# A wait for each pair of indirect DMAs in the scatters and gathers of a routed expert layer

### What does this kernel compute?

```python
def _L0_ffn_ref(x, router_W, router_b, ln_g, ln_b, W1, b1, W2, b2):   # E = 8, K = 2
    logits = x @ router_W + router_b
    w, idx = jax.lax.top_k(logits, K)
    w = jax.nn.softmax(w, axis=-1)
    gates = jnp.einsum('bske,bsk->bse', jax.nn.one_hot(idx, E, dtype=x.dtype), w)
    ...
    xhat = (x - mu) * jax.lax.rsqrt(var + EPS)
    h = xhat[:, :, None, :] * ln_g + ln_b
    a = jax.nn.gelu(jnp.einsum('bseh,ehf->bsef', h, W1) + b1, approximate=False)
    y = jnp.einsum('bsef,efh->bseh', a, W2) + b2
    y = y + x[:, :, None, :]
    return jnp.einsum('bseh,bse->bsh', y, gates)

x = x + jnp.tanh(g_xattn[0]) * _L0_xattn_ref(_layernorm(x), ctx_1024, ...)
x = x + jnp.tanh(g_ffn[0]) * _L0_ffn_ref(_layernorm(x), ...)
x = x + jnp.tanh(g_xattn[1]) * _L1_xattn_ref(_layernorm(x), ctx_1024, ctx_1024, ...)
x = x + jnp.tanh(g_ffn[1]) * _L1_ffn_ref(_layernorm(x), ...)
```

### Which lines change?

In `scatter(b)` and `gather(b)` the loop over t issues two indirect DMAs for each of the four blocks. Before, GpSimd waited once, after all eight, for all landings. Now it waits at the end of each turn of the loop for the landing of all that it has issued. The transfers, their order and the semaphores' final values are the same.

```diff
@@ scatter(b)
                             out=xs_dram, in_=xh[b % 2][:, t, :], in_offset=None,
                             out_offset=bass.IndirectOffsetOnAxis(ap=rowI[:, k, b, t:t + 1], axis=0),
                         ).then_inc(scattered[b], 16)
-                pool.wait_ge(scattered[b], 16 * 2 * T)
+                    pool.wait_ge(scattered[b], 16 * 2 * (t + 1))
@@ gather(b)
                             out=dst[:, at + t, :], in_=y_dram[b // BH], out_offset=None,
                             in_offset=bass.IndirectOffsetOnAxis(ap=getI[:, k, T * b + t:T * b + t + 1], axis=0),
                         ).then_inc(gathered[b] if b else first_gathered[t], 16)
-                for done in [gathered[b]] if b else first_gathered:
-                    pool.wait_ge(done, 16 * 2 * (T if b else 1))
+                    if b:
+                        pool.wait_ge(gathered[b], 16 * 2 * (t + 1))
+                    else:
+                        pool.wait_ge(first_gathered[t], 16 * 2)
```

### Where does the old version spend its time?

How to read it: one execution, slowest core, us unless ns; L and a number is a source line. 1 busy time by engine, 2 the same in 40 slices (tenths; PEclk the granted TensorE clock), 3 DMA queues, 4 the chain that set the end, 5 groups by cost and what they waited for, 6 DMA issues and landing times.

```text
span 492.8 us, 8605 instructions
## 1 busy us (share of the span) xinstructions
PE 390.6 (79%) x2823; PEld 292.2 (59%) x2823; DVE 318.1 (65%) x989; ACT 230.9 (47%) x503; POOL 207.3 (42%) x226
## 2 busy tenths in 40 slices
PE   0598899478686697788987997887893977769897
PEld 0466476355454396787886895464562555456776
DVE  4498225878677858877677685369669363864632
ACT  1343716348153544344544775856553354316132
POOL 7871522323605015246264535766523332344233
PEclk9875869699579979999999997988886898979899
DMA  5999100000101102122232113010000000000001
GB/s 157 329 399 417 46 1 1 1 1 0 44 0 45 29 15 82 44 71 81 76 92 82 48 45 86 12 44 0 2 1 0 2 1 0 1 1 21 15 7 44
DMA packets 34152, 28.91 MB, mean 59 GB/s; under 512 B 6672, under 2 KB 30013, under 8 KB 34109
## 3 DMA queue, kind: packets, MB, share of 16 engines
q1 hardware_dynamic: 31247, 24.00, 15.1%
q0 software_dynamic: 2048, 4.20, 2.8%
q10 hardware_dynamic: 814, 0.17, 0.2%
HBM read 12.63 MB, written 15.73 MB: 58 GB/s over the span
## 4 chain that ended last, share of the span: by engine, by line
DVE 41%; PE 39%; issue 8%; ACT 6%; DVEq 2%; DMA 2%; ACTq 1%; SPq 0%; POOL 0%; POOLq 0%
PE ps L803 30%; DVE mpad L1330 5%; PE ps L898 3%; DVE xn L1247 3%; PE ps L903 2%; DVE rs L1231 2%; DVE st6w L1241 2%; DVE rt L1230 2%; DVE rt L1229 2%; DVE Pr L1580 2%; DVEq L1566 2%; DVE xa L1247 1%; PE ps L838 1%; DVE Pr L1573 1%; PE ps L932 1%
## 5 line engine op out<-in xcount | busy, mean ns | idle before, releaser
L650 ACT ACTIVATE Pr<-ps 128x512 f32<-128x512 f32 x96 | 53.4, 594 | 72.4 <-PE ps L803 71.9
L803 PE MATMUL ps<-Z,K 128*128 128x512 f32 (+1 forms) x216 | 77.5, 460 | 6.8 <-DVE w L1524 3.2
L764 ACT ACTIVATE Pr<-ps,wcur 128x128 f32<-128x128 f32 x184 | 52.2, 369 | 59.5 <-PE ps L803 58.7
L1330 DVE TENSOR_REDUCE mpad<-ps 128x4 f32<-128x308 f32 x128 | 52.5, 470 | 42.3 <-PE ps L803 42.3
L460 POOL TENSOR_TENSOR Z<-qf,Z 32x512 fp32r<-32x512 f32 x32 | 41.7, 1303 | 59.9 <-ACT qf L629 57.8
L803 PE MATMUL ps<-K,Z 96*128 96x308 f32 x128 | 42.4, 416 | 27.8 <-DVE mpad L1330 20.1
L803 PEld LDWEIGHTS ps<-Z,K 128*128 128x128 f32 (+1 forms) x216 | 40.6, 204 | 21.5 <-issue 11.2
L803 PEld LDWEIGHTS ps<-K,Z 96*128 96x128 f32 x128 | 26.1, 224 | 42.4 <-DVE mpad L1330 28.5
L803 PE MATMUL ps<-Pr,wcur 128*128 128x128 f32 x368 | 50.6, 281 | 0.0
L1567 DVE COPY wcur<-w 128x1156 f32 x46 | 39.0, 849 | 17.9 <-issue 17.8
L803 PE MATMUL ps<-wcur,Pr 128*128 128x128 f32 x368 | 48.9, 276 | 0.7 <-ACT Pr L764 0.7
(11 more groups left out here) (217 smaller groups left out, 680.3 us busy)
## 6 DMA issues: line engine op xcount, KB each, us to landing
expert_rows<-yg SPq DMA_DIRECT2D x16, 576.0 KB, 6.8
w<-in_L_ffn_W SPq DMA_DIRECT2D x16, 256.0 KB, 5.4
Pr<-expert_rows SPq DMA_DIRECT2D x46, 64.0 KB, 1.8
expert_out<-Pr SPq DMA_DIRECT2D x46, 64.0 KB, 1.5
X<-in_x SPq DMA_DIRECT2D x4, 256.0 KB, 4.0
out<-X SPq DMA_DIRECT2D x3, 256.0 KB, 2.3
w<-in_L_ffn_b SPq DMA_DIRECT2D x1, 512.0 KB, 6.1
yg<-expert_out,getI POOLq DMA_INDIRECT x32, 2.5
```

The lines of the kernel that those rows point to most:

```text
L650: eng.activation(Pr[:, n % 2, g, :], ps[:, S0 + i % 2, :], ACT.Exp, scale=SCALE).then_inc(p_sb, 1)
L764: ins = eng.activation(hid[:, i % 2, c, :], ps[:, HB[p][i % 2], P * c:P * (c + 1)], ACT.Gelu, bias=wcur[:, i % 4, B1_AT + c:B1_AT + c + 1])
L803: return nc.tensor.matmul(o, w, x, start=start, stop=stop)
L1330: dve.tensor_reduce(mpad[:, t, at:at + HG], ps[:, F + j % 3, 0:KG].rearrange("p (h k) -> p h k", h=HG), AX.X, ALU.max).then_inc(mx_done, 1)
```

### How fast was the old version?

| what | value |
|---|---|
| time before, median of 3 runs | 494.42 us (494.24 to 497.63) |
| the profiled execution | 494.7 us, its span 492.8 us |
| busy, share of the span: TensorE matmuls | 390.6 us, 79% |
| VectorE | 318.1 us, 65% |
| ScalarE | 230.9 us, 47% |
| GpSimd | 207.3 us, 42% |
| chain that ended last, by engine | VectorE 41%, TensorE 39%, "issue" 8%, ScalarE 6%, DMA 2% |
| indirect gathers (L509), 32 | 32.5 us busy, 1015 ns each |
| indirect scatters (L469), 32 | 33.4 us busy, 1056 and 1029 ns each (two groups of 16) |

### What did the forecast say?

The prediction took GpSimd's new waits as mostly hidden, except where TensorE's maxima and VectorE wait for it: 4.2 + 0.3 + 1.2 + 0.5 = 6.2 us on 494.4 gives 500.6 us, range 497.4 to 503.8.

### What happened to the run time?

The edit cost 1.7% of the run time.

| | before | after |
|---|---|---|
| median of the timed runs, same chip | 494.87 us (492.76 to 498.37) | 504.56 us (499.08 to 508.88) |
| ratio, 95% interval | | 1.0169 (1.0126 to 1.0212) |
| the profiled execution, its span | 494.7 us, 492.8 us | 502.64 us, 500.8 us |
| TensorE matmuls / VectorE / GpSimd busy | 390.6 / 318.1 / 207.3 us | 395.2 / 319.8 / 207.7 us |

The change makes the kernel slower by 1.7%: 1.0169 x 494.42 = 502.8 us, 8.4 us more. Executions of one kernel spread by about 2% here, and the ratio leaves out those more than 1.5% above the fastest of the same kernel, so that it can be smaller than that of the plain medians (1.0196 here).

The account below looks back on a forecast made before the run.

Parts of the forecast that it names:

- gather of batch 3: Gather later by both delays, 8 to 9 us; its followers have slack up to the maxima at 340.84; put at 0.3 us.
- early calls: Scatters and gathers of batches 0 and 1: 1.2 us for batch 0, batch 1 mostly hidden, last scatter 0.5, other scatters nothing.
- The price of a wait: Each of three new waits between a call's four pairs costs GpSimd 1.3 us, up to 1.6; 3.9 to 4.8 us per call.
- The stall behind the gather of batch 2: TensorE's maxima wait for GpSimd's first lower-half subtraction of Q, slack 0.2 us; 3.7 to 4.6 us shows, say 4.2.
- VectorE's wait for the fourth block of batch 0: In the expert loop, batch 0's gather lands at 259.5 while VectorE reads the fourth block at 258.36: 1.2 us.
- the last scatter: Awaited by the second half's tile loads; put at 0.5 us, the other scatters at nothing.

### Why the forecast of 6.2 us held in direction and came out 2.2 us short

The change costs 1.7%, 8.4 us, which makes 502.8 us of 494.42; 6.2 us and 500.6 had been forecast, with 497.4 to 503.8 as the range (the plain median of the timed runs, 504.56 us, lies just above it). That the sum came this close is partly luck: it lacked 2.3 us for a slower clock and 1.3 us for the gather of batch 3, and held 1.7 us for early calls that cost nothing measurable.

**The main cause** is that GpSimd, held up by the new waits in the gather of batch 2, brings TensorE's next operand 4.37 us late, and TensorE stands still for it 4.94 us instead of 0.75. With the waits of the gathers of batches 2 and 3 alone the kernel took 1.0123 (1.0084 to 1.0162) of the time before; with the waits in the four scatters and the first two gathers alone 0.9971 (0.9917 to 1.0025). The two do not quite add up to the 1.0169 of the whole: some 3.7 us lies between, within the intervals. Behind the gather of batch 2 GpSimd has to make the lower part of the queries for TensorE's next row maxima. Its three waits between pairs add up to the 4.37 us, and TensorE idles until the first of those subtractions is done. That GpSimd's being late is enough to stop TensorE was shown without any wait between DMAs: with 4 us of useless fills behind the gather the same idle time appeared (4.71 us), and with 8 us of them it was 11.35 us and the kernel took 1.0226 (1.0184 to 1.0268) of the time before.

**The price of a wait** between two pairs was put at 1.3 to 1.6 us and measured 1.46 (4.37 / 3) in the gather of batch 2. The Trainium skill, on the page "DMA: Bandwidth & Descriptors", section "Anatomy of one DMA — SWDGE (gpsimd) path", gives such a DMA a fixed cost of about 2.0 us, most of it the receipt of the write; the trace agrees as far as it goes, with 2.5 us from the issue of a gather to its landing, 0.94 of them GpSimd's own.

**The stall behind the gather of batch 2** was put at 4.2 us, since GpSimd's first subtraction was ready only 0.2 us before the maxima that wait for it. From the first issue of that gather to the maxima it took 14.19 us before and 18.32 us after, 4.1 us more. This term held.

**What the stall does to the clock** was left out of the forecast, and this is its largest miss. In the 7.2 us behind the idle time TensorE ran at a granted clock of 0.53, where the same work had 1.00 before: 2.3 us more up to VectorE's next normalisation statistics (10.80 against 8.47). With the idle time filled with products of constants up to 0.76 us before the maxima, the first 4 us were back at 0.94 and 0.7 of the 2.3 us came back; the rest of that stretch fell to 0.58 nevertheless. That is one execution, the longest of its ten (507.35 us, median 499.25). In the times the same filling gave back more: the kernel took 1.0058 (1.0025 to 1.0090) of the time before instead of 1.0169, 5.5 us less, and with a shorter filling 1.0087 (1.0033 to 1.0140). So the idle time costs more than its own length, by 2.3 us in the traces and perhaps by more in the total; where the rest arises is not shown. The page "TensorE: Matmul & The Clock Gate" of the Trainium skill, section "Part 1: The HAM clock gate (the "warmup" mystery)", says that the clock of an idle array goes down to 1.2 GHz and that it comes back after sustained work; by that rule, the trace agrees, with 0.53 of full clock behind 4.94 us of idle time.

**The gather of batch 3** was put at 0.3 us, since its followers on GpSimd seemed to have slack, and it cost 1.6 us in the trace (21.68 against 20.09 from those statistics, of batch 2's rows, to VectorE's first reduction of batch 2's maxima). The times do not resolve it: with waits in the gathers of batches 2 and 3 the kernel took 1.0123 of the time before, with those of batch 2 alone 1.0141 (1.0045 to 1.0238). Slack was looked for only at TensorE's wait for GpSimd, which stayed at 1.30 us. The loss is on VectorE: GpSimd's keys and subtractions now run in one piece on top of the chain of 128x4 operations that makes the next norm. Here are both, first the changed kernel, then the one before:

```profile
343.66 2.70 POOL L442 TENSOR_TENSOR K<-kst,maskK 128x308 fp32r<-128x308 f32 x4 [1.53 <-DMA yg<-expert_out,getI]
...
343.86 0.54 DVE L1231 SCALAR_TENSOR_TENSOR rt<-rs 128x4 f32<-128x4 f32 x1
...
344.44 0.62 DVE L1232 TENSOR_TENSOR rt<-rt,ve 128x4 f32<-128x4 f32 x1
...
345.09 0.63 DVE L1233 SCALAR_TENSOR_TENSOR rs<-rt,rs 128x4 f32<-128x4 f32 x1
...
346.61 1.13 DVE L1233 SCALAR_TENSOR_TENSOR rs<-rt,rs 128x4 f32<-128x4 f32 x1
```

```profile
335.84 1.10 DVE L1229 SCALAR_TENSOR_TENSOR rt<-rs 128x4 f32<-128x4 f32 x1
...
336.98 0.16 DVE L1230 TENSOR_TENSOR rt<-rt,ve 128x4 f32<-128x4 f32 x1
```

An operation that takes 0.16 us alone takes 0.54 to 0.63 beside a key product (0.67 us each) and 1.1 beside a subtraction (1.3 us each). From the statistics to the start of the scaling VectorE needed 339.52 - 333.87 = 5.65 us before and 349.32 - 342.13 = 7.19 us after, 1.5 us more. With the waits in the gather of batch 2 alone, where the keys are out of the way of that chain, this piece was as long as before (20.20 against 20.09). The page "SBUF — State Buffer" of the Trainium skill, section "Summary: rules for kernel authors", says that a VectorE operation with two SBUF inputs and a GpSimd operation that reads SBUF block each other for a whole instruction; by that rule, the trace agrees, with the 0.16 us that became 0.54 to 1.13.

**The early calls** are the four scatters and the gathers of batches 0 and 1. VectorE's wait for the fourth block of batch 0 was put at 1.2 us and was 1.47 us in the changed kernel and 0.89 us where only the early calls waited; with those alone no time was lost that could be measured. The 0.5 us for the last scatter, which the loads of the second half's tiles wait for, did not show: in the changed kernel GpSimd began that scatter 0.86 us later than before (216.28 against 215.42), and the first gather, behind the tiles that wait for it, 0.43 us later (242.66 against 242.23); with the waits in the early calls alone the gather of batch 2 began no later than before (299.24 against 299.68).

**What was given back.** In the profiled execution the parts behind are 0.65 and 1.20 us shorter than before. The sum of its parts is 1.8 us (up to the gather of batch 2) + 4.13 + 2.33 + 1.59 - 0.65 - 1.20 = 8.0 us, the difference of the spans. The first and the last two terms are not pinned on the change: in eight profiled executions, of kernels with all, some or none of these waits, that gather began at 298.42 to 302.95 us, latest in one with no added wait ahead of it, and the last part took 135.71 to 140.05 us.

**What stays open.** Equal lateness of GpSimd did not give equal totals. With three waits in the gather of batch 2 alone the kernel took 1.0141 (1.0045 to 1.0238) of the time before; with as much in fills, long or tiny, 0.9986 (0.9922 to 1.0049) and 0.9994 (0.9954 to 1.0034), though TensorE's wait and the slow stretch behind it were the same. By the plain medians of all executions the gap is smaller, 6.7 us over the kernel before against 1.9 and 2.7 us. The profiled executions with fills had 6 us less in the work behind; the one with long fills had a granted clock of 1.00 in a piece that the kernel before and the changed one ran at 0.68. Whether the fills cause that course of the clock, or whether executions fall into one of a few courses and the single 4 us is hidden in their spread (492.04 to 501.06 us for the tiny fills), isn't settled. Nor is it excluded that the late landing of the gathered rows, which the fills leave at its old time, takes a part in the total of the waits. It isn't needed for a loss: twice the delay, in fills alone, was not hidden (1.0226). So the local cost is shown; how much of it one such stall leaves in the total is known only as a range from nothing to 1.4%.

### What carries over to other kernels?

A wait for a DMA in the stream of a helper engine costs what that engine makes next, for whom, and with how much slack: of eight calls with the same three waits, six cost nothing that showed and two cost 1.2%. Keep issues back to back and wait once; to wait behind the work that others are waiting for would follow from this, but was not tried here. Price a new stall of TensorE with the slow stretch behind it (here 4.1 us brought 2.3 more), and look for slack on the engine that shares something with the late one as well as on the one that waits for it.

### What was not expected of the hardware?

- The granted clock is 0.53 for some 7 us behind a stall of 4.9 us. Where the stall was filled with work up to 0.76 us before its end, the one execution traced shows 0.94 and then 0.58, a slow stretch moved rather than removed; yet the times fell from 1.0169 to 1.0058 of the kernel before.
- VectorE's operations on 128x4, 0.16 us alone, take 0.54 to 1.13 us while GpSimd runs its products, the longer ones beside the longer products.
- A stall of 4 us that is certain in the trace can be lost in the time: executions of one and the same kernel were 9 us apart (492.04 and 501.06 us), with granted clocks from 0.873 to 0.892.
